# A latent-attention layer on 8 cores: vector rotation split around a slot's maximum, and a new order of projections at the opening of attention

**Trace summary.** How to read it: one execution, slowest core, us unless ns; L and a number is a source line. 1 busy time by engine, 2 the same in 40 slices (tenths; PEclk the granted TensorE clock), 3 DMA queues, 4 the chain that set the end, 5 groups by cost and what they waited for, 6 DMA issues and landing times.

```text
span 2150.6 us, 40671 instructions; the slowest of 8 cores (2137.2 to 2150.6 us)
## 1 busy us (share of the span) xinstructions
PE 2089.9 (97%) x15070; PEld 1202.5 (56%) x15070; DVE 1045.5 (49%) x2214; ACT 681.4 (32%) x1062; POOL 90.6 (4%) x147
## 2 busy tenths in 40 slices
PE   4899999999999999999999998999999999999999
PEld 3787444666666666666666653444444444444444
DVE  5673000566666666666666653444333344444433
ACT  3564000555555555555555530000000000000000
POOL 1000000000000000000000010000000000000000
PEclk8999999999999999999999999999999999999999
DMA  9868643598888898888888999998899998888964
GB/s 234 273 210 184 139 74 55 90 135 134 135 135 136 136 136 135 135 136 136 136 136 128 136 249 200 222 201 191 194 195 194 192 186 191 195 193 192 194 173 110
DMA packets 586031, 352.37 MB, mean 164 GB/s; under 512 B 482672, under 2 KB 518128, under 8 KB 580208
## 3 DMA queue, kind: packets, MB, share of 16 engines
q1 hardware_dynamic: 521008, 227.59, 53.8%
q0 software_dynamic: 46256, 88.61, 25.6%
q10 hardware_dynamic: 18576, 33.56, 5.1%
HBM read 284.09 MB, written 25.17 MB: 144 GB/s over the span
## 4 chain that ended last, share of the span: by engine, by line
PE 94%; DMA 2%; DVE 2%; issue 1%; ACT 1%; SPq 1%; DVEq 0%; ACTq 0%
PE ps_all L1373 20%; PE ps_all L1344 18%; PE ps_all L752 8%; PE ps_all L806 7%; PE ps_all L868 6%; PE ps_all L885 6%; PE ps_all L869 6%; PE ps_all L826 5%; PE ps_all L815 5%; PE ps_all L838 4%; PE ps_ka L690 2%; PE ps_kb L692 2%; PE ps_all L935 2%; DMA wg_r<-w_nat 1%; PE ps_x L662 1%
## 5 line engine op out<-in xcount | busy, mean ns | idle before, releaser
L1344 PE MATMUL ps_all<-oT,wo_r 128*128 128x512 bf16 x1824 | 404.4, 380 | 8.9 <-DMA wo_r<-wout_t 8.9
L1081 DVE TENSOR_REDUCE negm<-ps_all 128x1 f32<-128x2048 f32 (+7 forms) x256 | 347.7, 1358 | 80.0 <-PE ps_all L869 62.9
L1149 ACT ACTIVATE P<-ps_all,negm 128x2048 bf16<-128x2048 f32 (+7 forms) x256 | 313.0, 1224 | 228.9 <-DVE negm L1081 228.5
L1344 PEld LDWEIGHTS ps_all<-oT,wo_r 128*128 128x128 bf16 x1824 | 178.8, 98 | 225.4 <-issue 11.5
L1417 ACT ACTIVATE g_t<-ps_all,bias 128x512 f32<-128x512 f32 x64 | 44.0, 687 | 792.2 <-PE ps_all L1373 792.2
L1449 DVE TENSOR_SCALAR w_nat<-q_st,scz 128x128 bf16<-128x128 int32 x1024 | 268.3, 346 | 45.2 <-DMA q_st<-q_t 30.4
L1459 DVE TENSOR_TENSOR g_t<-ps_all,g_t 128x512 f32<-128x512 f32 x63 | 43.6, 691 | 477.5 <-ACT g_t L1417 477.5
L868 PE MATMUL ps_all<-kn,qn 128*128 128x512 bf16 (+1 forms) x640 | 228.8, 357 | 6.6 <-ACT P L1149 2.3
L869 PE MATMUL ps_all<-krT,qr 128*128 128x512 bf16 (+1 forms) x640 | 223.7, 358 | 0.0
L1078 DVE TENSOR_TENSOR ps_all<-ps_all,mask_sb 128x256 f32<-128x256 f32 x256 | 110.2, 431 | 177.6 <-PE ps_all L869 174.6
L806 PE MATMUL ps_all<-c_qT,wh 128*128 128x512 bf16 x768 | 176.2, 379 | 0.0
(11 more groups left out here) (96 smaller groups left out, 2027.0 us busy)
## 6 DMA issues: line engine op xcount, KB each, us to landing
q_st<-q_t SPq DMA_DIRECT2D x62, 1024.0 KB, 7.4
xa<-x_ln SPq DMA_DIRECT2D x32, 1024.0 KB, 7.9
wo_r<-wout_t POOLq DMA_DIRECT2D x64, 512.0 KB, 6.4
wh<-wh_t POOLq DMA_DIRECT2D x32, 640.0 KB, 9.5
x_t<-x_res ACTq DMA_DIRECT2D x64, 256.0 KB, 5.4
out_own<-x_t ACTq DMA_DIRECT2D x63, 256.0 KB, 4.1
wqd_bf<-wqd_t POOLq DMA_DIRECT2D x12, 1024.0 KB, 10.1
xn_scr<-xnT_own SPq DMA_DIRECT2D x1, 8192.0 KB, 37.3
```

Source lines behind the costliest of these rows:

```text
L1081: ve.tensor_reduce(negm[h % 2][:, p:p + 1], ps_all[:, 512 * fb:512 * fb + 256 * (i + 1)], axis=AX.X, op=ALU.max, negate=True).then_inc(s_m ...
L1149: ac.activation(P[i][:], ps_all[:, 512 * fb:512 * fb + 256 * (i + 1)], AF.Exp, bias=negm[h % 2][:, p:p + 1], accum_out=sums[h % 2][:, p:p ...
L1344: mm = pe.matmul(bank(P_BANKS[u % 6]), wo_r[k][:, (K % 16) * 128:(K % 16) * 128 + 128], oT[:, K * NT + hf * 512:K * NT + hf * 512 + 512], ...
```

**Old kernel.**

| what | before |
|---|---|
| time, median of 3 runs (lowest) | 2153.71 us (2150.8) |
| the profiled execution: its span on the slowest core | 2150.6 us |
| spans of the 8 cores in it | 2137.2 to 2150.6 us |
| TensorE busy | 2089.9 us, 97% |
| VectorE busy | 1045.5 us, 49% |
| ScalarE busy | 681.4 us, 32% |
| TensorE busy from 500 to 1100 us (attention, 600 us) | 596.8 us |
| TensorE busy from 376 to 420 us (opening of attention, 44 us) | 41.15 us |
| TensorE waiting for output weights by DMA at line 1344 | 8.9 us in 2 waits |
| rotary product with the cosine (line 1053) | 32 times, mean 692 ns |

**Computes.**

```python
xn = _layernorm(x, axis=-1)                        # x: 4 x 2048 x 4096
c_q = xn @ w_q_down                                # to 1536
q_nope = (c_q @ w_q_up_nope)                       # 32 heads x 128
q_rope = (c_q @ w_q_up_rope)                       # 32 heads x 64
c_kv = xn @ w_kv_down                              # to 512
k_rope = (xn @ w_k_rope)                           # 64
q_rope = _apply_rope(q_rope, inv_freq, mscale)     # [x1*c - x2*s, x1*s + x2*c]
k_rope = _apply_rope(k_rope, inv_freq, mscale)
...
scores = q_lat @ c_kv.T + q_rope @ k_rope.T        # per head, q_lat = q_nope through w_uk
probs = softmax(causal(scores / sqrt(192)))
out = (probs @ c_kv) through w_uv, @ w_out
g = silu(xn @ dequantised(qweight, scales, zeros).T + bias)
x = x + out * g
```

**Change tried.** VectorE's rotation of the next queries becomes two functions: the product with the cosine stays after the maximum of slot 3, and the product with the sine and the two combinations come after the maximum of slot 4. Head 0's opening takes two key projections first, then the rotary and query projections, the other keys and two value projections, all ahead of the first scores; the banks alternate as before, so the groups' numbers shift by two. ScalarE executes one small exponential in the phase of the query latents, after four of their 24 copies. The last transpose of latent rows moves: number 15 now comes between groups 0 and 1, where it had come between groups 1 and 2.

```diff
         def rotary_group(n):
-            return n if n < 2 else own_groups_done(n - 2) + 2
+            return n + 2 if n < 2 else own_groups_done(n - 2) + 2
@@ ScalarE, copies of the query latents
                     ac.copy(c_qT[:, m * NT + t * 512:m * NT + t * 512 + 512], bank(5 + n % 2)
                             ).then_inc(q_cp, 1)
+                if m == 1:
+                    ac.activation(sd[0][:], cf_sb[:, 2:3], AF.Exp)
@@ TensorE, query latents
             for m in range(12):
-                if m < 2:
-                    transpose_latent(14 + m)
+                if m == 0:
+                    transpose_latent(14)
...
+                    if n == 1:
+                        transpose_latent(15)
@@ TensorE, opening of attention
             pe.wait_ge(a_trcp, 16)
+            pe.wait_ge(q_cp, 23)
+            project_k(0, 0)
             pe.wait_ge(q_cp, 24)
+            project_k(0, 1)
             project_r(0, 0)
             project_r(0, 1)
             project_q(0, 0)
-            for t in range(4):
-                project_k(0, t)
+            project_k(0, 2)
+            project_k(0, 3)
+            project_v(0, 0)
+            project_v(0, 1)
...
                     if p == 0:
-                        if h == 0:
-                            project_v(0, 0)
-                            project_v(0, 1)
                         project_v(h, 2)
@@ VectorE
-            def rotate(half):
-                n = n_r[0]
-                n_r[0] += 1
+            def rotate_cosine(n, half):
                 g = rotary_group(n)
                 ve.wait_ge(pj_mm, g + 1)
                 if n >= 1:
                     ve.wait_ge(r_out, 2 * n)
...
+            def rotate_rest(n, half):
                 ve.tensor_tensor(qr_b[:].rearrange("p (t a n) -> p t a n", t=4, a=4), src,
                                  st.unsqueeze(2).broadcast_to([128, 4, 4, 32]), ALU.mult
                                  ).then_inc(pj_cp[k], 1)
...
             ve.wait_ge(att_ld, 48)
-            rotate(0)
-            rotate(1)
+            for n in range(2):
+                rotate_cosine(n, n)
+                rotate_rest(n, n)
             for h in range(H):
                 for p in range(8):
                     s = 8 * h + p
                     maxima(s)
+                    if p == 4 and h < 30:
+                        rotate_rest(h + 2, h % 2)
                     done = s - LAG - 3
                     if done >= 0 and done % 4 == 0:
                         outputs(done // 4)
                     if p == 3 and h < 30:
-                        rotate(h % 2)
+                        rotate_cosine(h + 2, h % 2)
@@ ScalarE, attention
             ac.wait_ge(xs_st, 16)
+            keep_k(0, 0)
+            keep_k(0, 1)
             skip_rotary()
             skip_rotary()
             keep_q(0, 0)
-            for t in range(4):
-                keep_k(0, t)
+            keep_k(0, 2)
+            keep_k(0, 3)
+            keep_v(0, 0)
+            keep_v(0, 1)
...
                     if p == 0:
-                        if h == 0:
-                            keep_v(0, 0)
-                            keep_v(0, 1)
                         keep_v(h, 2)
```

More of the change, by code:

```diff
@@ L1038, in _ @@
         def _(ve):
-            n_r = [0]
-            def rotate(half):
-                n = n_r[0]
-                n_r[0] += 1
+            def rotate_cosine(n, half):
                 g = rotary_group(n)
-                k = g % 2
                 ve.wait_ge(pj_mm, g + 1)
@@ L1049, in rotate @@
                     ve.wait_ge(r_out, 2 * n)
-                src = bank(5 + k).rearrange("p (t a n) -> p t a n", t=4, a=4)
+                src = bank(5 + g % 2).rearrange("p (t a n) -> p t a n", t=4, a=4)
                 ct = cosq[:, 128 * half:128 * half + 128].rearrange("p (t n) -> p t n", t=4)
-                st = sinq[:, 128 * half:128 * half + 128].rearrange("p (t n) -> p t n", t=4)
                 ve.tensor_tensor(qr_a[:].rearrange("p (t a n) -> p t a n", t=4, a=4), src,
@@ L1055, in rotate @@
                                  ).then_inc(r_prod, 1)
+            def rotate_rest(n, half):
+                g = rotary_group(n)
+                k = g % 2
+                src = bank(5 + k).rearrange("p (t a n) -> p t a n", t=4, a=4)
+                st = sinq[:, 128 * half:128 * half + 128].rearrange("p (t n) -> p t n", t=4)
                 ve.tensor_tensor(qr_b[:].rearrange("p (t a n) -> p t a n", t=4, a=4), src,
```

**Predicted.** The prediction took TensorE to bound the kernel, so only its idle time could be gained: 3.6 us removed at the opening, a new 0.4 us wait, nothing for the split, about 3.2 us less, giving 2150 us, range 2140 to 2157.

**Outcome.** Run time went up by 0.7%.

The changed kernel was first measured slower, 1.007 times the kernel before (95% interval 1.0047 to 1.0092). Its two comparable executions took 2164.66 and 2166.12 us against 2147.87 to 2153.71 us. Measured again, unaltered, it was faster both times, by half a per cent. Ratios here compare only executions in which no die stood clearly behind the other; over all six executions of the first batch the median was 2311.98 us.

What follows compares the result with a forecast made beforehand.

Steps and rivals of the forecast that it cites:

- 8.9 us wait: Wait for output weights, said to be larger than the gain and possibly to fall otherwise; a reason for the range.
- 13 us between cores: Difference between cores, said to be larger than the gain and possibly to fall otherwise; a reason for the range.
- The split should be worth nothing.: Mid attention: slot 4's maximum and exponential start about 1.4 us earlier, but no TensorE gap closes; worth nothing.
- no gap in mid attention: Mid attention: TensorE busy 596.8 of 600 us, with no gap for slot 4's earlier maximum or exponential to close.
- the bank would come free in time: Mid attention: sine product ends near 813.3 us, projection needing its bank starts at 814.76, about 1.4 us of slack.
- The table loaded before: Opening of attention: the 1.28 us table load ahead of the query copy, a 1.64 us TensorE wait, is done earlier.
- 3.6 us of idle time all removed: Opening of attention: TensorE's waits of 0.93, 1.64 and 1.03 us for latent, query and key copies all go.
- The transpose moved in the latent phase is the same work.: Latent phase: the moved transpose was called the same work, with no gain or loss counted.
- The new wait of 0.4 us.: Opening: the third slot's scores wait 0.4 us for slot 0's exponential, as two value projections no longer stand between.
- The other side.: Each of 30 heads: later bank release or queries 2 us later cost 1.5 us, 45 us in all; over 2% slower, chance 0.01.

**Why the prediction was wrong.**

In this part a core "at full clock" is one whose mean granted clock was at least 0.994. I forecast 2150 us, 3.2 us less than before for the opening and nothing for the split rotation, within 2140 to 2157. The first measurement lay above that range (2164.66 us at best), the two later ones a little below it (medians of 2138.87 and 2138.02 us). Two things failed: the range left no room for a lower clock, and the sum put the split of the rotation, the largest term, at nothing.

**The main cause of the measured outcome.** The first ratio, 1.007 times the kernel before, did not come from the change. It came from one pair of cores whose granted clock averaged 0.983 or 0.984 in each of the two executions compared, at a cost of 29 to 30 us; all other cores of those executions spanned 2127.5 to 2136.0 us, less than any core of the profiled kernel before (2137.2 to 2150.6 us). In the profiled execution the low clock, 0.81, set in before 100 us on one pair, ahead of every changed instruction, and after 1800 us on another. The kernel run twice more gave ratios of 0.9955 and 0.9952, with low clocks in 2 of 18 executions. With the first batch that makes 8 of 24, and the kernel before had them in 8 of 40. My range was reasoned from an 8.9 us wait and 13 us between cores, and put a lower clock at nothing, although one of the three runs before had taken 2337.49 us.

What the change itself does is save about 7 us, a third of a per cent on a core at full clock (medians of 2140.4 and 2133.4 us). The time of the slowest core fell by more, 12.5 us (2151.41 to 2138.87). The rest goes with a single core that stood over 6 us above the median of the eight in 18 of 32 executions of the kernel before and in 1 of 16 of the changed kernel. In the two profiles that show such a core it alone waited for output weights, 8.9 and 9.2 us. My range had that wait as a matter of chance; why it comes more seldom in the changed kernel is not shown.

Why the first six executions all had a low clock is open; what sets it was not tested. The Trainium skill, "TensorE: Matmul & The Clock Gate", Part 1, describes a peak-current limit that takes a whole die to 13/16 of the clock and holds it while the load lasts. The level agrees (0.81 in the rows); the rest does not: a pair of cores fell alone, and rose to 1.00 again in mid attention under the same dense work.

**"The split should be worth nothing."** The split puts the cosine product of the rotation after the maximum of slot 3 and the rest of it after that of slot 4. This step failed, and it was the largest term: with the split alone, cores at full clock took 8.2 us less than before (2132.2 against 2140.4 us). With the rotation in one piece again and the rest of the change kept they took 3.2 us more than before, and 10.2 us more than the changed kernel. I had said that TensorE had no gap in mid attention. The profile before had one: from the start of two small matmuls to the start of slot 6's scores 0.40 us passed, and after the change 0.11 us. Those scores wait for the exponential of slot 4, which waits for slot 4's maximum, which stood behind all four operations of the rotation. With only the cosine product ahead, that maximum starts about 1.4 us earlier and the wait is gone, 0.29 us in each of 30 heads, 8.7 us. I looked at the projection that needs the bank and at the share of busy time, 596.8 of 600 us, in which a matmul's drain covers most of such a gap. The list of waits named it in only three of 30 heads (0.5, 0.5 and 0.2 us); its fourth wait for an exponential, 1.2 us, comes after those heads and stayed. That the bank would come free in time was right: the sine product ended at 842.46 us, the projection that takes that bank started at 843.90.

**"The table loaded before", and 3.6 us of idle time all removed.** These were TensorE's three waits at the opening of attention. Mis-sized: of 3.60 us, 2.48 went. The small exponential did load its table, at 234.24 us for 1.28 us on core 1. A second load of the same length still stood at 372.62 us, in front of the first copy of attention, and TensorE waited 1.12 us for that copy. So the early load spared nothing here, and the time that went, went by the new order, as far as the timeline shows. The Trainium skill, "ScalarE: Activation LUTs", What ACT_TABLE_LOAD costs, gives about 1283 ns for one; the trace agrees, with 1.28 us.

**"The transpose moved in the latent phase is the same work."** True of the work, wrong of the wait: before, TensorE waited 1.6 us for the first copy of query latents, because ScalarE takes its copies in order and the copy of the last latent rows, ahead of it, needs that transpose; with the transpose one group earlier the wait is gone on every core. Opening and transpose together offer 4.1 us by these waits.

**The new wait of 0.4 us.** I expected slot 2's scores to wait that long for slot 0's exponential, and it was 0.17 us. I missed what follows it: TensorE waits 2.9 to 9.6 us for slot 0's turned probabilities. The load of head 2's weights, 640 KB, starts when head 0's projections are done. In the new order that is 0.4 us after the first transposes, where it had been 1.5 us after them. The first transpose then took 10.7 to 17.4 us on the cores with a clock of 1.00 there, in place of 4.5 to 6.1. On core 1 it took 17.4 us in place of 5.7 and the load 16.6 in place of 9.2, and the granted clock fell to 0.74 of full over 400 to 410 us, when TensorE stood idle. Holding that load back until four slots were turned brought the first transpose to 5.8 us on core 1, took the wait away and 5.4 us off (2128.0 us). With the split rotation and the old opening the same edit brought 0.7 us (2131.5 us). So the new opening is worth 3.5 us, and in the kernel as changed, 1.2 us above the split alone, it gives all of that back and more.

**The other side.** I had named a wait of 1.5 us in every head, for the bank that the rotation frees later or for the rotated queries, as the way to a slower kernel. No trace showed one.

**What to carry to other kernels.**

Where three engines pass a tile round in a ring, look for the wait between the starts of instructions, not in busy shares: 0.29 us a head, hidden behind a drain, was worth more (8.2 us) than the visible idle time of the opening (3.6 us). Work that another engine doesn't need soon goes behind the reduction that it does need. Pulling a stage forward also pulls forward the transfers that its end releases; check what they then meet. And with eight cores, read a difference of under one per cent from cores at the same granted clock, over several batches.

**What the runs showed of the hardware.**

- One pair of cores of a die can run at a granted clock of 0.81 for hundreds of us while the other pair of that die is at 1.00: in the profiled execution of the first batch core 4 at 100 to 550 us, core 7 at 1830 to 2190 us.
- A 640 KB load that started 0.4 us after the first transpose of probabilities took 9.8 to 16.6 us on six cores, and that transpose 10.7 to 17.4 us. With 1.5 us between them, on the eight cores of the kernel before, the load took 7.4 to 9.8 us and the transpose 4.5 to 6.1.
- A TensorE idle time of 9.64 us was followed by a lower clock. Core 1 of the changed kernel, with the columns of the stretches above:

```profile
390.00:400.00 10.00, 9.83 (x95) 6.45 (x94) 5.36 (x7) 6.91 (x12) 0.53 (x1) 1.00 0.73 55
400.00:410.00 10.00, 1.12 (x6) 0.29 (x3) 4.15 (x6) 1.92 (x4) 0.00 (x0) 0.74 1.17 75
410.00:420.00 10.00, 9.24 (x51) 5.19 (x52) 2.51 (x4) 2.12 (x4) 0.00 (x0) 0.75 0.55 108
```

  The mean over 410 to 420 us was 0.75, from which I estimate about half of it at 1.2 GHz, with work waiting: 51 matmuls began, against 112 on the same core before.
- An exponential executed early did not spare the table load at the next stage's first copy: core 1 had four loads in place of three, and the same 1.28 us at the opening.
